# Filling the token products to 128 rows, counting on VectorE, and pairing 64-row passes in linear attention

### What is the reference?

```python
h = _L0_tok_ref(x, ...)                       # DFT power, mel filters, log, DCT, projection
h = h + _L0_attn_ref(_layernorm(h), ...)      # 12 heads; only the 100 largest scores of a row are kept
h = h + _L0_ffn_ref(_layernorm(h), ...)       # 8 experts, 2 chosen
h = h + _L1_attn_ref(_layernorm(h), ...)      # linear attention with ReLU features
h = h + _L1_ffn_ref(_layernorm(h), ...)       # 16 experts, 8 chosen

# in _L0_attn_ref
attn = jnp.einsum('bhnd,bhmd->bhnm', q, k) * SCALE
kth = jax.lax.top_k(attn, TOPK)[0][..., -1:]
attn = jnp.where(attn >= kth, attn, -jnp.inf)
attn = jax.nn.softmax(attn, axis=-1)

# in _performer_relu_attention
qp = jax.nn.relu(jnp.einsum('bhnd,md->bhnm', q * data_normalizer, projection)) + KERNEL_EPS
kp = jax.nn.relu(jnp.einsum('bhnd,md->bhnm', k * data_normalizer, projection)) + KERNEL_EPS
```

### Which lines change?

- Tokens: the two weight matrices stand in 128 x 128 tiles with zeros beyond their rows and columns, set by VectorE; the frames get 28 further rows (copies of the first ones, met by zero weights), and the products run over 128 rows and 128 columns.
- Attention: the last count is eight compares on VectorE, each with its own sum, in the second quarter of a period; the halving and the reduction are gone. The steps that start a new unit move from the second quarter to the third.
- Linear attention: of q and k the second, 64-row part of the sum is done as two 64-row products on the two halves of the array's rows, for which GpSimd copies 64 rows of x to the upper half. The features are made likewise, by 64-row products in pairs that fill both PSUM banks together.

```diff
@@ -198,10 +200,10 @@
         w["d_rem"] = own([128, T1 // 4, 256], late)
         w["d_2"] = own([128, T1, C], late)
         phase()
-        frames = own([FRAME, B * N])
-        sq = own([2 * BINS, 2, CH])
-        lge = own([MELS + 1, 2, CH])
-        mel_tok = own([MELS + 1, C])
+        frames = own([128, B * N])
+        sq = own([128, 2, CH])
+        lge = own([128, 2, CH])
+        mel_tok = own([128, C])
 
 
         st6 = sb("st6", [P, 2, 6])
...
 
         @block.sync
         def _(sp):
-            sp.dma_start(frames, d["frames"]).then_inc(loaded["tok"], 16)
+            sp.dma_start(frames[0:FRAME, :], d["frames"]).then_inc(loaded["tok"], 16)
+            sp.dma_start(frames[FRAME:128, :], d["frames"][0:128 - FRAME, :]).then_inc(loaded["tok"], 16)
             for k in ("tok", "a", "b", "c", "d"):
                 if k == "d":
 
                     sp.wait_ge(h_set["A"], B)
                 if k == "tok":
+                    sp.wait_ge(zeros_set, 1)
                     sp.dma_start(mel_tok[MELS:MELS + 1, :], d["btok"]).then_inc(loaded["tok"], 16)
                 for name in LOADS[k]:
                     if name == "b_bd":
...
                         sp.dma_start(b_bd[0:E0, :], d[name]).then_inc(loaded[k], 16)
                     elif name == "c_qk":
                         for i in (0, 1):
-                            sp.dma_start(w["c_qk"][:, :, i, 0:C],
-                                         d[name][:, :, i * C:(i + 1) * C]).then_inc(loaded[k], 16)
+                            sp.dma_start(w["c_qk"][:, 0, i, 0:C],
+                                         d[name][:, 0, i * C:(i + 1) * C]).then_inc(loaded[k], 16)
+                            sp.dma_start(w["c_qk"][64 * i:64 * i + 64, 1, i, 0:C],
+                                         d[name][0:64, 1, i * C:(i + 1) * C]).then_inc(loaded[k], 16)
+                    elif name in ("dft", "mel2"):
+                        rows, cols = d[name].shape
+                        sp.dma_start(w[name][0:rows, 0:cols], d[name]).then_inc(loaded[k], 16)
                     elif name in ("b_g", "b_u"):
                         sp.dma_start(w[name][:], d[name][:, 0, :]).then_inc(loaded[k], 16)
                         rest = d[name][0:64, 1, :].rearrange("q (j o c) -> q j o c", o=2, c=128)
...
 
             a_pad(unit(0, 0, 0, 0))
 
-            def carry():
-
-                pool.tensor_tensor(carrier[0:1, 3:4], carrier[0:1, 2:3], carrier[0:1, 2:3], ALU.add)
-
-            def a_above(u):
-
-                n, ub = u[3:]
-                m = n_par(u)
-                padded = n + 5
-                pool.wait_ge(qz_set, min(padded, UNITS) if isinstance(n, int) else padded)
-                pool.wait_ge(step_set, n + 3)
-                ge(pool, p_set, UH * (n - 1))
-                ge(pool, halfsum_set, n)
-                carry()
-                for t in range(UT):
-                    ins = pool.tensor_scalar(mk[:, m, t, :], s_sb[:, ub, t, 0:N],
-                                             thr[:, (m + 4) % 2, 3, t:t + 1], None, ALU.is_ge)
-                ins.then_inc(mk_set, 1)
-                pool.wait_ge(mk_set, n + 1)
-                ge(pool, bad_set, n)
-                pool.tensor_tensor(halfsum, mk[:, m, :, 0:N // 2], mk[:, m, :, N // 2:N],
-                                   ALU.add).then_inc(halfsum_set, 1)
-
             def a_period(b, g, p):
-                if unit(b, g, p, 4):
-                    a_above(unit(b, g, p, 4))
                 if unit(b, g, p, -1):
                     a_pad(unit(b, g, p, -1))
 
...
 
+            def c_upper(b, p):
+
+                pool.wait_ge(xt_set[2], b + 1)
+                ge(pool, cq_ps, b - 1)
+                pool.tensor_tensor(carrier[0:1, 3:4], carrier[0:1, 2:3], carrier[0:1, 2:3], ALU.add)
+                pool.tensor_copy(xU[64:128, p, :], xT[0:64, p, 1, :]).then_inc(xu_set[2], 1)
+                pool.wait_ge(xu_set[2], b + 1)
+
             for m in (0, 1):
+                if m == 1:
+                    batches(pool, lambda b, p, first, last: c_upper(b, p))
+
                 def body(b, p, first, last, m=m):
...
@@ -555,13 +548,13 @@
             for c in range(NCH + 2):
                 if c < NCH:
                     ge(pe, sq_set, c - 1)
-                    pe.matmul(bank[c % 2][0:2 * BINS, 0:CH], w["dft"][:],
+                    pe.matmul(bank[c % 2][:, 0:CH], w["dft"][:],
                               frames[:, c * CH:(c + 1) * CH], start=True, stop=True).then_inc(dft_ps, 1)
                 if 1 <= c <= NCH:
                     k = c - 1
                     pe.wait_ge(sq_set, k + 1)
                     ge(pe, log_set, k)
-                    pe.matmul(bank[4][0:MELS, 0:CH], w["mel2"][:], sq[:, k % 2, :],
+                    pe.matmul(bank[4][:, 0:CH], w["mel2"][:], sq[:, k % 2, :],
                               start=True, stop=True).then_inc(mel_ps, 1)
                 if c >= 2:
                     k = c - 2
...
@@ -800,9 +793,16 @@
                 ge(pe, cq_set, 4 * b)
                 for i in (0, 1):
                     for tile in (0, 1):
-                        ins = two_k(bank[1 + i][:, tile * N:(tile + 1) * N],
-                                    lambda t: w["c_qk"][:, t, i, 128 * tile:128 * tile + 128],
-                                    lambda t: xT[:, p, t, :])
+                        pe.matmul(bank[1 + i][:, tile * N:(tile + 1) * N], w["c_qk"][:, 0, i, 128 * tile:128 * tile + 128],
+                                  xT[:, p, 0, :], start=tile == 0, stop=False, skip_group_check=True)
+                pe.wait_ge(xu_set[2], b + 1)
+                for tile in (0, 1):
+                    for i in (0, 1):
+                        rows = slice(64 * i, 64 * i + 64)
+                        x = xT[rows, p, 1, :] if i == 0 else xU[rows, p, :]
+                        ins = pe.matmul(bank[1 + i][:, tile * N:(tile + 1) * N],
+                                        w["c_qk"][rows, 1, i, 128 * tile:128 * tile + 128], x,
+                                        start=False, stop=True, skip_group_check=True)
                 ins.then_inc(cq_ps, 1)
 
             def c_v(b, p):
@@ -814,24 +814,32 @@
             def c_qp(b, p):
 
                 pe.wait_ge(cq_set, 4 * b + 4)
-                for u in range(3):
-                    ge(pe, f_set, 7 * b + u - 1)
-                    for i in (0, 1):
-                        pair = 2 * u + i
-                        tile, t = pair // 4, pair % 4
-                        ins = pe.matmul(feat_bank(p, u)[:, i * N:(i + 1) * N], bd[:, t, :],
-                                        qT[:, p, 0, tile, :], start=True, stop=True)
-                    ins.then_inc(f_ps, 1)
+                ge(pe, f_set, 7 * b)
+                for i in (0, 1):
+                    for u in (0, 1):
+                        rows = slice(64 * u, 64 * u + 64)
+                        ins = pe.matmul(feat_bank(p, u)[:, i * N:(i + 1) * N], bd[rows, 2 * u + i, :],
+                                        qT[rows, p, 0, 0, :], start=True, stop=True)
+                        if i == 1:
+                            ins.then_inc(f_ps, 1)
+                ge(pe, f_set, 7 * b + 1)
+                for i in (0, 1):
+                    ins = pe.matmul(feat_bank(p, 2)[:, i * N:(i + 1) * N], bd[0:64, i, :],
+                                    qT[0:64, p, 0, 1, :], start=True, stop=True)
+                ins.then_inc(f_ps, 1)
 
             def c_kp(b, p):
 
                 for half in (0, 1):
-                    for tile, n in ((0, 4), (1, 2)):
-                        u = 3 + 2 * half + tile
-                        ge(pe, f_set, 7 * b + u - 1)
-                        pe.matmul(feat_bank(p, u)[0:P, 0:n * 128],
-                                  qT[:, p, 1, tile, half * P:half * P + P],
-                                  bd[:, 0:n, :], start=True, stop=True).then_inc(f_ps, 1)
+                    low, high = 3 + 2 * half, 4 + 2 * half
+                    ge(pe, f_set, 7 * b + high - 1)
+                    pe.matmul(feat_bank(p, low)[0:P, 0:256], qT[0:64, p, 1, 0, half * P:half * P + P],
+                              bd[0:64, 0:2, :], start=True, stop=True)
+                    high_ins = pe.matmul(feat_bank(p, high)[0:P, 0:256], qT[64:128, p, 1, 0, half * P:half * P + P],
+                                         bd[64:128, 2:4, :], start=True, stop=True)
+                    pe.matmul(feat_bank(p, low)[0:P, 256:512], qT[0:64, p, 1, 1, half * P:half * P + P],
+                              bd[0:64, 0:2, :], start=True, stop=True).then_inc(f_ps, 1)
+                    high_ins.then_inc(fh_ps, 1)
...
@@ -1081,7 +1089,8 @@
 
             def c_qk(b, p):
                 sc.wait_ge(cq_ps, b + 1)
-                ge(sc, f_ps, 7 * (b - 1))
+                ge(sc, f_ps, 5 * (b - 1))
+                ge(sc, fh_ps, 2 * (b - 1))
                 for i in (0, 1):
                     for tile in (0, 1):
                         sc.activation(qT[:, p, i, tile, :],
```

(72 more changed lines are left out.)

### What does the profiler show before the change?

One profiled execution on the slowest core, in us unless ns is written; L12 is line 12 of the kernel. 1 busy time (PEld: TensorE's weight loads), 2 busy tenths in 40 slices (PEclk: granted clock), 3 DMA queues, 4 the chain that ended last, 5 costly groups with the idle time before them and its releaser, 6 DMA issues. The chain is left out here.

```text
span 2834.0 us, 41038 instructions
## 1 busy us (share of the span) xinstructions
PE 2251.7 (79%) x11650; PEld 1893.4 (67%) x11650; DVE 1809.2 (64%) x6540; ACT 1347.3 (48%) x3978; POOL 742.2 (26%) x929
## 2 busy tenths in 40 slices
PE   7656676666666666666469999999999899999999
PEld 3446565556556555655457777777888678888888
DVE  3378888888888878898756666664444333433333
ACT  1587687776767767777322232321111122222222
POOL 0144344343444534443402212210000011111110
PEclk9877676776767666776559999999999899999999
DMA  4000000000000000000020000000000000000000
GB/s 107 1 1 1 2 1 1 1 1 1 1 1 1 1 1 1 1 1 1 1 68 1 1 0 0 0 1 1 0 0 0 1 4 7 6 6 6 6 6 9
DMA packets 8941, 17.45 MB, mean 6 GB/s; under 512 B 1910, under 2 KB 7772, under 8 KB 8284
## 3 DMA queue, kind: packets, MB, share of 16 engines
q1 hardware_dynamic: 5920, 12.28, 1.6%
q10 hardware_dynamic: 2848, 3.46, 0.4%
HBM read 12.27 MB, written 3.07 MB: 5 GB/s over the span
## 5 line engine op out<-in xcount | busy, mean ns | idle before, releaser
L967 ACT ACTIVATE late<-arena,late 125x250 bf16<-125x250 f32 x1152 | 562.9, 498 | 133.6 <-DVE late L1282 133.6
L624 PE MATMUL bank<-w_ident,late 125*125 125x125 f32 x768 | 200.6, 406 | 388.2 <-DVE late L1389 387.5
L624 PEld LDWEIGHTS bank<-w_ident,late 125*125 125x125 f32 x768 | 153.9, 281 | 407.4 <-DVE late L1389 404.9
L1511 DVE TENSOR_TENSOR pair<-pair,arena 128x500 f32<-128x500 f32 x192 | 172.7, 905 | 354.8 <-PE bank L758 297.8
L461 POOL TENSOR_SCALAR pair<-arena,late 125x250 bf16<-125x250 f32 x384 | 370.1, 978 | 0.0
L638 PEld LDWEIGHTS bank<-vaug,late 125*125 125x125 f32 x1536 | 265.1, 251 | 99.4 <-ACT late L977 85.1
L604 PE MATMUL bank<-late 128*125 128x251 f32 x768 | 296.5, 529 | 21.5 <-POOL late L441 18.1
L638 PE MATMUL bank<-vaug,late 125*125 125x17 f32 x1536 | 253.6, 302 | 58.1 <-ACT late L977 58.0
L758 PE MATMUL bank<-late,pair 128*125 128x192 f32 x1536 | 274.8, 332 | 0.0
L758 PEld LDWEIGHTS bank<-late,pair 128*125 128x125 f32 x1536 | 246.6, 187 | 30.5 <-issue 21.9
L1062 ACT ACTIVATE pair<-bank 128x500 f32<-128x500 f32 x192 | 104.0, 585 | 293.6 <-PE bank L736 282.4
(11 more groups left out here) (173 smaller groups left out, 4786.1 us busy)
## 6 DMA issues: line engine op xcount, KB each, us to landing
out_h<-osb ACTq DMA_DIRECT2D x16, 187.5 KB
late<-in_d SPq DMA_DIRECT2D x1, 2304.0 KB, 13.6
arena<-in_frames SPq DMA_DIRECT2D x1, 1562.5 KB
late<-in_d SPq DMA_DIRECT2D x1, 1536.0 KB, 6.6
w_b_d<-in_b_d SPq DMA_DIRECT2D x1, 1152.0 KB
w_a_qk<-in_a_qk SPq DMA_DIRECT2D x1, 768.0 KB
w_b_g<-in_b_g SPq DMA_DIRECT2D x1, 768.0 KB
w_b_u<-in_b_u SPq DMA_DIRECT2D x1, 768.0 KB
```

The source lines that it names most:

```text
L624: ins = pe.transpose(bank[4][0:P, kh * N + half * P:kh * N + half * P + P], p_sb[:, s % 2, half, kh * P:kh * P + P], ident[0:P, 0:P])
L967: ins = sc.activation(junk[:, t, :], s_sb[:, ub, t, 0:N], ACT.Sign, bias=thr[:, (n_par(u) + k + 1) % 2, k, t:t + 1], scale=-1.0, accum_out ...
L1511: dv.tensor_tensor(hid[:, s % 2, :, :], gl[:, s % 2, :, :], c, ALU.mult).then_inc(hid_set[1], 1)
```

### How long did it take before?

| | |
|---|---|
| median of 3 runs | 2838.53 us (2834.61 to 2839.3) |
| profiled execution | 2835.78 us, span 2834.0 us, mean granted clock 0.84 |
| TensorE busy | 2251.7 us (79%) |
| VectorE busy | 1809.2 us (64%) |
| ScalarE busy | 1347.3 us (48%) |
| GpSimd busy | 742.2 us (26%) |

### Did it help?

New time over old: 1.0204, so slower.

The kernel takes 2894.61 us after the change (2890.64 to 2897.62, four runs) against 2838.26 us: a ratio of 1.0204, with a 95% interval of 1.019 to 1.0219. It is 56 us slower.

A forecast was written before the change was run, and what follows sets the result against it. The prediction took attention as bound by VectorE and linear attention by TensorE, with VectorE taking over in the token stage if filled passes run faster; -24, -7 and -2 us against 2838.26 us gave 2806 us, range 2765 to 2852.

The forecast's parts named there:

- -24 us in attention: Attention, 48 units: -0.8 us a unit from moving the count to VectorE, less 0.3 us for a later flag, net -0.5 us.
- -7 us in linear attention: Linear attention: pairs save about a third of the feature products and a little before them, against TensorE standing still for evictions.
- -2 us in the token stage: Token stage: if the filled passes run faster, VectorE takes over as the bound; -2 us with a larger load.
- The weighing of pairs against waits: Linear attention: saved products (q's features take 41.6 us in 14 batches) against evictions of 679 ns no longer overlapped; -7 us.
- 0.40 forecast: Attention: each of VectorE's eight one-input compares estimated at 0.40 us with its accumulator read, 3.2 us a unit.
- the 1.3 us a unit that GpSimd was held to cost VectorE: Attention: some 1.3 us a unit of slowing of VectorE by GpSimd, counted as saved when the count leaves GpSimd.
- VectorE's wait before the old reduction: Attention: VectorE stood idle 48.9 us before 33 of the reductions, 1.5 us a unit, counted as saved.
- the wait for the flag: Attention: a unit's later start delays ScalarE's first counting pass, so the flag behind it comes an estimated 0.3 us later.
- 6.04 us, the step to the last chunk: Token stage: the last chunk began 6.04 us after the one before, where the steady part has 6.58.
- The slower case: Attention: a compare costs the full 568 ns and the late start delays the flag a further half microsecond; about 2875 us.

### Why was the prediction wrong?

The forecast was 2806 us, as a sum of -24 us in attention, -7 us in linear attention and -2 us in the token stage. Measured: 2894.6 us, 56 us slower than the 2838.3 before. The main cause is TensorE's clock in linear attention. With that stage alone put back, the changed kernel took 2840.5 us; with the change in it, the stage went from 318.7 us to 371.2.

- **Linear attention, forecast -7 us, measured +52.5.** The step that failed is one that the forecast never made: it priced products and waits at the clock of the trace before, which was full (2.4 GHz) in every batch, and took it to stay. The weighing of pairs against waits failed too, but by little: at the full clock a batch took 18.4 us against 18.1, some 5 us more in the stage and not 7 less, as the 64-row pairs saved half a microsecond on q and k (17.6 us a batch with them alone) and the features in two banks lost 0.7 us (18.8 with them alone), TensorE now waiting 0.77 and 1.11 us for evictions that used to run beside its products. Over the 15 intervals from batch to batch, though, the clock now stood at 1.2 GHz for 92 us, and a batch with 20.5 us of that took 26.9 us, 8.5 more than at the full clock; at that rate 92 us cost some 38. Of the 43 us that the 15 intervals grew by, about 5 are the 0.3 us a batch, and the clock accounts for the other 38. The end of the stage after the last batch's start took another 11 us (48.6 against 37.4), for 42 us at the lower clock instead of 14.
- **What brought the clock down.** Both halves of that stage's change do it alone. The paired q and k products alone made batches shorter, 17.6 us, and yet the kernel 8 us slower than with the stage put back (2848.5 against 2840.5 us): the clock fell in every fourth batch, right after the thin context products that follow q and k. The paired features alone cost 38 us (2878.2 us); there the falls began among the features, around the waits. Filling those waits with idle products, or making the feature products over 128 rows, took away these falls and left those after the context, at 2880.2 us and, measured once, 2916.5. With 128 rows the longest wait, 1.11 us, stayed (the one of 0.77 us became 0.35), and still no fall came among the features. So standing at evictions is only half of the story. The Trainium skill, page "TensorE: Matmul & The Clock Gate", section "A second HAM failure mode: psum-queue depth-cycling", tells of a kernel whose short idle times between groups, from cycling through PSUM banks, make the clock swing between its two levels; the falls among the features agree with it (TensorE 10.92 of 13 us busy ahead of one, and none once the waits were filled), those after the context do not show such idle time (22.65 of 23 us busy by the profile).
- **What stays open.** In q and k, whether it is the fewer rows at work or standing at the change between 128 and 64 rows, and how much the shorter time of dense products before the thin ones adds. Unpaired 64-row products in q and k, which lengthened that stretch from 3.54 to 4.91 us, gave falls in every interval and 2935.1 us, so a shorter stretch is not needed; fewer rows and the changes between them were not told apart. The token stage before shows that a busy TensorE alone does not bring the full clock, and parts the two no better: its products over 100, 102 and 41 rows kept the engine busy without a break from 28 to 61 us, at the pace of the lower clock. Pairs as such do not bring a fall: the expert blocks use them throughout, and the second one ran some 556 us without a break at the full clock.
- **Attention, forecast -24 us, measured +12.5.** The compares were sized well: they follow one another after 0.39 us, against 0.40 forecast, eight of them 3.1 us a unit. (The 0.40 came from two two-input passes in 0.87 us, which the trace before shows, though not in the rows quoted for it.) Of the 1.3 us a unit that GpSimd was held to cost VectorE, about 1.0 came back: 0.10 us on each of eight two-input passes and 0.06 on each of four others. The two waits decided. VectorE's wait before the old reduction went (-1.5 us a unit), but the wait for the flag, forecast to come 0.3 us later, grew by 0.9 us: that is the term that was too small. A unit's start stood a quarter of a period later and held up ScalarE's first counting pass (54.2 us of new idle time in 900 us) and what follows it. With the start put back into the second quarter and the counts into the third, the kernel (with the old linear attention) took 2787.0 us instead of 2840.5. So the forecast had the direction right for a count on VectorE, and the order of the steps took the gain; whether it was the late start or the early counts was not told apart by the times, though ScalarE's wait for the start (56.2 us) went with the move. Of the 1.2 us by which a period then became shorter, the flag's wait explains 0.77; the rest was not taken apart, and the granted clock in attention rose as well, from 0.66 and 0.69 in two stretches of 100 us to 0.76 and 0.74.
- **Token stage, forecast -2 us, measured -9.8.** The forecast took 6.04 us, the step to the last chunk, for VectorE's own pace. It held TensorE's 2.9 us of products and VectorE's work one after the other. With the products filled, TensorE came to the full clock at 24.2 us (between 21.3 and 24.6 us in all eight kernels that fill them), where before the first rise came at 84.5 us, when the stage's products were done. So a 500-column product took 0.84 us instead of 1.92 (the filled ones, too, took 1.67 until the rise), and a chunk came every 4.68 us instead of 6.58. The forecast left the clock out here as well, and was 8 us too cautious.
- **The slower case.** The forecast put the case in which a compare costs 568 ns and the flag comes half a microsecond later still at about 2875 us. By its own terms it is 48 units of 8 x 0.17 + 0.5 us on top of 2806, some 2894 us. That this is nearly the measured time is chance: the compares cost 0.39 us, and the loss lies in another stage.

### What carries over to other kernels?

A stage in which TensorE is all but always busy at the full clock has a second price beside its products: a change that thins its work, by waits for two banks filled at once or, as here, by 64-row products among 128-row ones ahead of thin ones, can halve the clock for a stretch, and then shorter batches come out longer. So read the granted clock of the stage after every such change, batch by batch, before the busy times. It works the other way too: the token stage won 9.8 us when its products were filled to 128 rows and the full clock came early. And when work is moved between the slots of a pipeline, follow what the moved step releases on the other engines: with the start of a unit a quarter later, the same count made attention 12.5 us longer that made it 39.7 us shorter with the start in its old place and the count behind it (1323.6 us against 1363.3).

### What did the runs show of the hardware?

- Products over 128 and over 64 rows in turn slow each other: 16 passes of q and k took 4.91 us where 128 rows throughout took 3.54, both at the full clock, 0.17 us for each of eight changes. It is the change that costs: 64-row passes that follow one another start 0.21 us apart, as 128-row ones do. The Trainium skill, page "TensorEngine Tiling (Array Packing)", section "Key Properties", says that changing the tiling mode drains TensorE; the trace agrees as far as a change costs time, and shows that time as busy, not as a wait. That it is a drain no run shows.
- Two 64-row products do run side by side: eight passes of 250 columns on the two halves of the rows took about 1.1 us, where eight full passes took 1.85.
- The trace's record of the granted clock has no entry ahead of its first change (84.5 us before, 24.2 us after), and a view prints 1.00 there. In the token stage it reads 1.00 up to 50 us both before and after, yet a 500-column product took 1.92 us before and, after, 1.67 us until 24.2 us and 0.84 from then on. In such a first stretch the pace of the products tells the clock.
- With GpSimd's compares gone, a two-input pass of VectorE over 125 x 250 elements fell from 568 to 472 ns; a compare with its sum, 125 x 250, took 465 ns, and the next began 0.39 us after it.
